# Attention edges in stretches of 640 a partition, with their ends joined by one-hot products, in a graph-attention kernel

**Profiler page.** One profiled execution on the slowest core, in us unless ns is written; L12 is line 12 of the kernel. 1 busy time (PEld: TensorE's weight loads), 2 busy tenths in 40 slices (PEclk: granted clock), 3 DMA queues, 4 the chain that ended last, 5 costly groups with the idle time before them and its releaser, 6 DMA issues.

```text
span 2557.3 us, 33957 instructions
## 1 busy us (share of the span) xinstructions
PE 1163.6 (45%) x12439; PEld 981.5 (38%) x12439; DVE 1877.1 (73%) x3127; ACT 681.3 (27%) x696; POOL 1716.6 (67%) x1690
## 2 busy tenths in 40 slices
PE   4652000001011000000104499588988989989486
PEld 2221000001001000000003255378988988889466
DVE  8887678998779989886307500158989988989556
ACT  1110004344435444443201011222222222222221
POOL 0005777777777777777777577777777777777370
PEclk9775555555555555555555555579999999999657
DMA  9502113333233333334321707112222222222101
GB/s 341 191 1 69 48 36 130 104 99 101 83 102 100 101 101 101 103 100 135 85 50 37 89 7 193 24 13 39 30 38 30 26 38 30 27 38 26 30 10 34
DMA packets 138178, 187.94 MB, mean 73 GB/s; under 512 B 77629, under 2 KB 96255, under 8 KB 131439
## 3 DMA queue, kind: packets, MB, share of 16 engines
q1 hardware_dynamic: 83958, 122.34, 14.7%
q0 software_dynamic: 54080, 63.61, 14.5%
HBM read 98.53 MB, written 87.32 MB: 73 GB/s over the span
## 4 chain that ended last, share of the span: by engine, by line
POOL 40%; DVE 29%; issue 16%; PE 12%; DMA 1%; ACT 1%; DVEq 1%; POOLq 0%; SPq 0%; ACTq 0%
POOL arena L751 36%; DVE arena L1391 13%; DVE arena L1394 9%; PE psum L1077 5%; DVE arena L2007 3%; POOL d_adseed L841 2%; DVE arena L1956 2%; PE psum L1038 2%; PE psum L1050 2%; POOL d_qseed L775 2%; PE psum L1124 1%; PE psum L1155 1%; DMA arena<-in_x 1%; DVE arena L1941 0%; PE psum L927 0%
## 5 line engine op out<-in xcount | busy, mean ns | idle before, releaser
L1391 DVE TENSOR_TENSOR arena<-arena 128x512 f32<-128x512 f32 (+17 forms) x1331 | 766.3, 615 | 214.6 <-DMA arena<-d_ac,arena 65.8
L751 POOL DMA_INDIRECT arena<-in_kv,arena x640 | 662.0, 1034 | 195.1 <-issue 195.1
L751 POOL DMA_INDIRECT arena<-d_h,arena x668 | 643.3, 963 | 203.6 <-issue 203.6
L1077 PE MATMUL psum<-arena 128*128 128x128 bf16 x10080 | 607.8, 224 | 28.7 <-issue 10.6
L1077 PEld LDWEIGHTS psum<-arena 128*128 128x128 bf16 x10080 | 597.3, 100 | 32.5 <-issue 28.2
L874 PE MATMUL psum<-arena 128*128 128x128 f32 (+3 forms) x402 | 92.0, 399 | 1027.5 <-DVEq L1467 800.6
L874 PEld LDWEIGHTS psum<-arena 128*128 128x128 f32 (+3 forms) x402 | 70.6, 207 | 1050.0 <-DVEq L1467 815.7
L1394 DVE TENSOR_SCALAR arena<-arena 128x512 bf16<-128x512 f16 (+8 forms) x1067 | 332.5, 372 | 35.1 <-DVE arena L2007 11.0
L1391 DVE TENSOR_TENSOR arena<-psum,arena 128x512 f32<-128x512 f32 (+2 forms) x179 | 141.9, 800 | 220.9 <-PE psum L1038 202.6
L751 POOL DMA_INDIRECT arena<-d_adst,arena x40 | 54.4, 1360 | 222.3 <-DVEq L1638 210.4
L1038 PEld LDWEIGHTS psum<-arena 128*128 128x128 f32 x512 | 113.7, 328 | 146.9 <-issue 110.5
(11 more groups left out here) (189 smaller groups left out, 1488.5 us busy)
## 6 DMA issues: line engine op xcount, KB each, us to landing
d_gs<-arena SPq DMA_DIRECT2D x32, 768.0 KB, 3.4
d_as<-arena SPq DMA_DIRECT2D x20, 1152.0 KB, 4.5
d_qseed<-arena SPq DMA_DIRECT2D x5, 4096.0 KB, 31.4
arena<-d_qseed SPq DMA_DIRECT2D x20, 1024.0 KB, 5.1
arena<-d_h,arena POOLq DMA_INDIRECT x668
arena<-in_kv,arena POOLq DMA_INDIRECT x640, 2.6
d_adseed<-arena SPq DMA_DIRECT2D x1, 4096.0 KB, 29.2
arena<-in_w_blocks SPq DMA_DIRECT2D x1, 2304.0 KB, 20.9
```

The source lines that it names most:

```text
L751: return pool.indirect_dma_start(out, None, table, bass.IndirectOffsetOnAxis(index[:, t:t + 1], 0))
L1077: last = nc.tensor.matmul(ps[2 + turn_of(b, m)][:, k * PICK_W:(k + 1) * PICK_W], pick_hot[m // 2 % 2][t][:, (m % 2 * BATCH + k) * P:(m % 2 ...
L1391: return V.tensor_tensor(o, a_, b_, op)
```

**Timings so far.**

| | before |
|---|---|
| three timed runs, median (lowest to highest) | 2560.63 us (2559.0 to 2561.45) |
| the profiled execution, time | 2559.14 us |
| the profiled execution, span | 2557.3 us |
| GpSimd (POOL) busy | 1716.6 us, 67% |
| VectorE (DVE) busy | 1877.1 us, 73% |
| TensorE (PE) busy | 1163.6 us, 45% |
| ScalarE (ACT) busy | 681.3 us, 27% |
| chain that ended last, by engine | POOL 40%, DVE 29%, issue 16%, PE 12% |

**Task.**

```python
def _L1_attn_ref(q, k, v, edge_index):
    qf = q.reshape(-1, NUM_HEADS, HEAD_DIM)          # 8 heads of 8
    kf = k.reshape(-1, NUM_HEADS, HEAD_DIM)
    vf = v.reshape(-1, NUM_HEADS, HEAD_DIM)
    src_idx = edge_index[0]
    dst_idx = edge_index[1]
    src = kf[src_idx]
    dest = qf[dst_idx]
    score = jnp.clip(jnp.sum(src * dest, axis=-1, keepdims=True) / SCALE, -5.0, 5.0)
    score = jnp.exp(score)
    msg = vf[src_idx] * score
    wV = jax.ops.segment_sum(msg, dst_idx, num_segments=num_seg)
    Z = jax.ops.segment_sum(score, dst_idx, num_segments=num_seg)
    x = wV / (Z + 1e-06)

t = _to_tokens(x)
t = t + _L1_attn_ref(_ln_t(t), L1_attn_k, L1_attn_v, L1_attn_edge_index)
t = t + _L1_ffn_ref(_ln_t(t), ...)                   # gating over 262,144 edges, four experts
```

**Modification.** A partition now holds one stretch of 640 edges; chunk c is columns 32c to 32c+31 of every partition. Indices are read from the sorted list in place, not by DMA from a copy. The query at the end of a chunk and the sums there are carried into the next chunk on VectorE, so only one gather of a first query is left. Each partition's last sum is carried to the following node by 64 products with one-hot matrices on TensorE (`join`), which takes the place of the read-back, the scan, `d_ac` and its 40 gathers. Chunk 0's gathers are issued as soon as the list is unpacked, ahead of the search; 12 of chunk 1's stand between the search and the scatter. Two of the gating's four counts are made on VectorE behind the join's one-hots and ahead of the nodes' sums. GpSimd's loop over the chunks is written out.

```diff
+JOIN_GROUPS = tuple((lo, lo + (hi_ - lo_) // 2) for lo_, hi_ in A_PIECES for half in (0, NT // 2)
+                    for lo in (half + lo_, half + (lo_ + hi_) // 2))
+JOIN_EACH = len(JOIN_GROUPS) // len(A_PIECES)
...
-            for out, src in ((d_asrc, a_key[1 - A_LAST][:, 0:A_W]), (d_adst, a_key[A_LAST][:, 0:A_W]), (d_adstq, list_nodes[:, 0:A_W])):
-                sp.dma_start(out.rearrange("(p j) -> p j", p=P), src.bitcast(I32)).then_inc(a_list_out, 16)
-            sp.wait_ge(cont_set, 1)
-            sp.dma_start(d_acont.rearrange("(p j) -> p j", p=P), run_cont[:, 0:A_W // A_RUN]).then_inc(cont_out, 16)
-            src_v = d_asrc.rearrange("(c p j) -> c p j", p=P, j=A_RUN)
-            dst_v = d_adst.rearrange("(c p j) -> c p j", p=P, j=A_RUN)
-            dstq_v = d_adstq.rearrange("(c p j) -> c p j", p=P, j=A_RUN)
-            seed_v = d_qseed.rearrange("(c p j) f -> c p j f", p=P, j=A_RUN)
-            out_v = d_as.rearrange("(c p j) f -> c p j f", p=P, j=A_RUN)
-
-            sp.wait_ge(a_list_out, 48)
-            for b in range(2):
-                sp.dma_start(a_sidx[b], src_v[b]).then_inc(a_idx_in[b], 16)
-                sp.dma_start(a_didx[b], dst_v[b]).then_inc(a_idx_in[b], 16)
-                sp.dma_start(a_fidx[b], dstq_v[b][:, 0:4]).then_inc(a_idx_in[b], 16)
+            sp.dma_start(d_adst.rearrange("(p j) -> p j", p=P), a_dst).then_inc(a_list_out, 16)
+            seed_v = d_qseed.rearrange("(p c j) f -> c p j f", p=P, j=A_RUN)
+            out_v = d_as.rearrange("(p c j) f -> c p j f", p=P, j=A_RUN)
...
-                    sp.dma_start(a_sidx[b], src_v[bass.ds(nxt, 1)].rearrange("c p j -> (c p) j")).then_inc(a_idx_in[b], 16)
-                    sp.dma_start(a_didx[b], dst_v[bass.ds(nxt, 1)].rearrange("c p j -> (c p) j")).then_inc(a_idx_in[b], 16)
-                    sp.dma_start(a_fidx[b], dstq_v[bass.ds(nxt, 1), :, 0:4].rearrange("c p j -> (c p) j")).then_inc(a_idx_in[b], 16)
                     sp.dma_start(q_seed[b], seed_v[bass.ds(nxt, 1)].rearrange("c p j f -> (c p) j f")).then_inc(a_seed_in[b], 16)
...
-            for b in range(2):
-                sp.wait_ge(a_rows_out[b], 16 * (A_CHUNKS // 2))
-            sp.wait_ge(cont_out, 16)
-            sp.dma_start(a_tail, d_as.rearrange("(c p j) f -> j p c f", p=P, j=A_RUN)[A_RUN - 1]).then_inc(a_tail_in, 16)
-            sp.dma_start(a_cont[0:A_F, :], d_acont[0:A_RUNS].partition_broadcast(A_F)).then_inc(a_tail_in, 16)
-            sp.wait_ge(a_car_taken, 5)
-            sp.dma_start(d_ac.rearrange("(c p) f -> p c f", p=P), a_car).then_inc(a_car_out, 16)
-
-
-            sp.wait_ge(a_car_out, 16)
+            sp.wait_ge(a_joined, len(JOIN_GROUPS))
...
+            def a_gather(c, lo=0, hi=A_RUN):
+
+                for j in range(lo, hi):
+                    gather_rows(kv[c % 2][:, j, :], io["kv"], a_src, c * A_RUN + j).then_inc(kv_in[c % 2], 16)
+
+            pool.wait_ge(a_list_set, 1)
+            a_gather(0)
             pool.wait_ge(run_set, 1)
-            pool.wait_ge(a_list_out, 48)
+            pool.wait_ge(a_list_out, 16)
             a_list_rows = d_adst.rearrange("(n j) -> n j", j=P)
...
-            def a_gather(b):
-
-                for j in range(A_RUN):
-                    gather_rows(kv[b][:, j, :], io["kv"], a_sidx[b], j).then_inc(kv_in[b], 16)
-
-            def a_gather_first(b):
-
-                gather_rows(q_first[b], d_q, a_fidx[b], 0).then_inc(kv_in[b], 16)
...
+            a_gather(1, 0, FILL)
             pool.wait_ge(pos_set, 1)
             pool.wait_ge(y_set, 1)
             pool.wait_ge(qseed_zero, 16 * (A_USED // P * CH // 8192))
@@ -787,17 +756,11 @@
                 for t in range(A_NEAR, NT):
                     scatter_q(t).then_inc(far_scattered, 16)
             pool.wait_ge(q_out, 32)
-            a_gather_first(0)
-            pool.wait_ge(a_idx_in[1], 48)
-            a_gather(1)
-            a_gather_first(1)
-            with pool.Fori(1, A_CHUNKS // 2) as it:
-                for b in range(2):
-                    pool.wait_ge(a_idx_in[b], it * 48 + 48)
-                    pool.wait_ge(a_used, it * 2 + (b - 1))
-                    pool.sem_inc(waits_carried, 1)
-                    a_gather(b)
-                    a_gather_first(b)
+            gather_rows(q_carry, d_q, q_head, 0).then_inc(q_first_in, 16)
+            a_gather(1, FILL)
+            for c in range(2, A_CHUNKS):
+                pool.wait_ge(a_used, c - 1)
+                a_gather(c)
...
-            for t in range(A_NEAR):
-                gather_rows(a_end[:, t, :], d_as, a_nodes.pos, t).then_inc(a_ends_in, 16)
-            pool.wait_ge(a_car_out, 16)
             for n, piece in enumerate(A_PIECES):
                 for t in tiles_of(piece, A_NEAR):
-                    gather_rows(a_before[:, t, :], d_ac, a_nodes.cidx, t).then_inc(a_before_in[n], 16)
+                    gather_rows(a_end[:, t, :], d_as, a_nodes.pos, t).then_inc(a_end_in[n], 16)
             with pool.If(n_far >= 1):
                 for t in range(A_NEAR, NT):
                     gather_rows(a_end[:, t, :], d_as, a_nodes.pos, t).then_inc(far_ends_in, 16)
-                    gather_rows(a_before[:, t, :], d_ac, a_nodes.cidx, t).then_inc(far_ends_in, 16)
...
+            def head_of_next():
+
+                pe.wait_ge(head_set, 1)
+                nc.tensor.matmul(ps[2][:, 129:130], ones, ln_sum[:, 1:2], start=True, stop=True)
+                nc.tensor.matmul(ps[2][:, 128:129], following, ln_sum[:, 0:1], start=True, stop=True).then_inc(head_shifted, 1)
...
+            def join():
+
+                for n, (lo, hi) in enumerate(JOIN_GROUPS):
+                    pe.wait_ge(join_set, 1 + lo // (NT // 2))
+                    if n >= 4:
+                        pe.wait_ge(a_before_set, n - 3)
+                    for t in range(lo, hi):
+                        last = nc.tensor.matmul(ps[4 + n % 4][:, (t - lo) * A_F:(t - lo + 1) * A_F], join_hot[:, t, :], a_tails, start=True, stop=True)
+                    last.then_inc(a_joined, 1)
...
-                act.wait_ge(kv_in[b], (c // 2 + 1) * 16 * (A_RUN + 1))
-                nc.scalar.copy(by_f[:, :, 0], q_first[b])
...
+            def join(_):
+                for n, (lo, hi) in enumerate(JOIN_GROUPS):
+                    act.wait_ge(a_joined, n + 1)
+                    nc.scalar.copy(a_before[:, lo:hi, :].rearrange("p i f -> p (i f)"), ps[4 + n % 4][:, 0:(hi - lo) * A_F]).then_inc(a_before_set, 1)
...
+            def row_ends():
+
+                heads, tails = a_dst.rearrange("p (c j) -> p c j", j=A_RUN)[:, 1:, 0], a_dst.rearrange("p (c j) -> p c j", j=A_RUN)[:, :-1, A_RUN - 1]
+                tt(chunk_cont[:, 1:], heads, tails, ALU.is_equal)
+                ts(q_head, a_dst[:, 0:1], float(TOKENS - 1), ALU.min)
+                step(V.tensor_copy(tail_node, a_dst[:, A_W - 1:]))
+                dve.wait_ge(head_shifted, 1)
+                step(V.tensor_copy(far_count, ps[2][:, 129:130]))
+                dve.sem_inc(far_set, 1)
+                step(tt(tail_link, tail_node, ps[2][:, 128:129], ALU.is_equal))
+                step(V.scalar_tensor_tensor(tail_node, tail_node, 1.0, tail_link, ALU.add, ALU.mult))
+                step(V.scalar_tensor_tensor(tail_node, tail_node, -1.0, node[:, 0:1], ALU.add, ALU.add))
+                step(ts(join_at, node, -1.0, ALU.mult, tail_node, ALU.add))
...
-                    for n_ in range(4):
-                        dve.wait_ge(found[1][n_], 256)
-                        for ins in count(16 * n_, 16 * n_ + 16):
-                            step(ins)
+                    for n_ in (2, 3):
+                        count_group(n_)
...
             a_lists = [k_[:, 0:A_W] for k_ in a_key]
-            step(unpack(a_lists, A_LAST, list_nodes[:, 0:A_W]))
+            unpack(a_lists, A_LAST)
             dve.sem_inc(a_list_set, 1)
-            runs(a_lists[A_LAST], A_RUN, 1)
+            far_edges()
             search_rows(a_lists[A_LAST], a_nodes, 1)
+            row_ends()
             conv_add(HALF // 2 - 1)
             n_far = dve.value_load(far_count[0:1, 0:1], min_val=0, max_val=P * A_W)
 
             dve.wait_ge(t_taken, HALF // 2)
-            dve.wait_ge(a_list_out, 48)
             layer_norm(1, 1e-5, square_a, 0, NT)
             dve.wait_ge(g_edges_in, 32)
             pack(g_key, G_W, TOKENS)
-            search_ends(a_nodes, 1, A_RUN, a_found, a_below)
+            search_ends(a_nodes, 1, a_found, a_below)
...
             def lay(c):
-                dve.wait_ge(a_idx_in[c % 2], c // 2 * 48 + 48)
-                d_ = a_didx[c % 2]
-                tt(a_nst[:, 1:], d_[:, 1:], d_[:, :-1], ALU.is_equal).then_inc(a_flags, 1)
+                d_ = a_dst[:, c * A_RUN:(c + 1) * A_RUN]
+                tt(a_nst[:, 1:], d_[:, 1:], d_[:, :-1], ALU.is_equal)
+                at_head = q_fm.rearrange("p (f j) -> p f j", j=A_RUN)[:, :, 0]
+                if c == 0:
+                    dve.wait_ge(q_first_in, 16)
```

(101 more changed lines are left out.)

87 lines of the change are left out of this document (20 added, 67 removed).

**Predicted.** GpSimd, issuing gathers about 1.25 us apart through the join, was taken to bound the part that changes. 57 + 24 + 10 - 5 = 86 us off 2560.6 gave about 2474 us, range 2460 to 2492.

**Effect.** The edit saved 3.0% of the run time.

| | before | after |
|---|---|---|
| timed runs, median (lowest to highest) | 2559.82 us (2558.4 to 2561.45) | 2482.14 us (2481.05 to 2483.26) |
| ratio, 95% interval | | 0.9695 (0.9682 to 0.9708) |
| profiled execution, time and span | 2559.14 us, 2557.3 us | 2483.26 us, 2481.5 us |
| GpSimd busy | 1716.6 us | 1670.0 us |
| VectorE busy | 1877.1 us | 1893.1 us |

The kernel is 77.7 us faster. Spans of single traces are given beside them.

A forecast was written before the change was run, and what follows sets the result against it.

The forecast's parts named there:

- The gathers of the carried sums: Behind the chunks, on the path: the 40 gathers from `d_ac` go, 1314.4 to 1371.5 us, saving 57 us.
- 19 gathers of a first query: In the chunks on GpSimd: 19 of the 20 first-query gathers go, 19 x 1.25 = 24 us saved.
- Chunk 0's gathers issued as soon as the list is there: Before the node search: GpSimd's first gathers start at 206.8 instead of 217.0 us, saving 10 us.
- VectorE later: Second sort begins some 34 us later, about a tie; with each chunk's small copies, 5 us lost waiting for used buffers.
- The counts and the one-hots: Around the join on VectorE: the two counts put ahead and the one-hots' setup are off the path.
- The strongest way to the other side: VectorE, late by 34 us, delays all gathers; chunks take 5 us more each, 2575 us; chance of slower 0.02.

**Why the prediction was right, and where its sum was off.**

The change was forecast to take the kernel from 2560.6 to 2474 us, with a range of 2460 to 2492 us. It took 2482.1 us, 77.7 us less than before. The main cause is that GpSimd, which issues indirect gathers without a pause through the attention and the join, has 59 of them less to issue: 40 of the carried sums, worth 58 us between the two kernels, and 19 of a chunk's first query, worth 23 us by the run with one gather per chunk put back. The large terms of the forecast held, so the time is no accident. The sum was about 8 us too low because one loss was too small in it and one was put at nothing.

- **The gathers of the carried sums, forecast 57 us.** They are gone, and GpSimd's lead over the kernel before grew from 14.8 us at the end of the gathers ahead of them to 73.0 us behind the search. That is 58 us, as forecast. Putting 38 gathers back cost only 40 us, since part of what they cost is won back: the last gather of the search behind them then lands 1.6 us instead of 10.5 us after its end, clear of two stores of the next stage's tables. So the term fits the step from the one kernel to the other, but it is no price of a gather alone.
- **19 gathers of a first query, forecast 24 us.** One more gather per chunk put back cost 23.2 us. Right.
- **Chunk 0's gathers issued as soon as the list is there, forecast 10 us.** GpSimd's first gather started at 206.6 instead of 217.0 us. With chunk 0's gathers behind the search again it started at 214.5 us, and the kernel took 7.6 us more. Right within what the times resolve.
- **VectorE later, forecast 5 us of waits for used buffers.** This step failed, in kind and in size. VectorE did have its positions 28 us later (34 had been forecast), but GpSimd never waited for a buffer. With chunk 0's gathers split so that VectorE had them as early as before, the kernel took 2481.2 us: lateness cost nothing. What was paid instead is that the gathers became longer. The 640 gathers of keys and values took 691.8 instead of 662.0 us, of which 14.7 us had stood in the search's gathers before, and 15 us is new. A gather that starts inside a running VectorE compare with both sources in SBUF waits for its end and takes about 0.82 us from there. Up to the end of the chunks GpSimd's lead was 21.7 us, 12 us less than the 10.4 of its earlier start and the 24 of the missing gathers together. The forecast looked at waits between gathers, and took 1.25 us for the pace of the gathers, though their mean duration before was 1034 ns, not the 940 of the rows it used.
- **What made them longer.** In the main the small VectorE operations that the change adds to each chunk to carry queries and sums over its boundary. With them left out, and all gathers and wide compares kept, the kernel took 2472.1 us, 10 us less, and what the gathers of the chunks took beyond 0.96 us each fell from 68 to 55 us in sum, against 54 us before the change. The number of wide compares is the same; what changed is how old a compare is when a gather meets it: 51 gathers of the chunks were made longer than 1 us by one before the change, 70 after it. Why these operations, of 0.19 to 0.37 us each, shift the meetings to the worse and not to the better was not settled.
- **The counts and the one-hots, forecast off the path.** VectorE had the time for them, but they hold up gathers too. The four one-hot compares lengthened four gathers by 5.3 us in sum (2.0 us of it at the last gather of the chunks); this is read from the trace alone, no run had the one-hots taken away. The two early counts lengthened two gathers by 3.1 us, and with all four counts at the end again the kernel took 2480.3 us, no difference that the times resolve. Between the chunks and the last gather of the nodes' sums GpSimd's lead fell by 6.9 us, from 21.7 to 14.8, for which the forecast had nothing.
- **The sum by the spans.** 10.4 + 23.7 (19 at the forecast pace of 1.25 us) - 12.4 in the chunks - 6.9 behind them + 58.2 through the carried sums and the search + 2.8 in the rest of the kernel, where nothing was changed, make 75.8 us. The last term was not looked into.
- **The strongest way to the other side, VectorE as the engine that all wait for, 2575 us.** It did not come. Its figure does not follow from its own terms either: 57 and 10 us less and twenty chunks of 5 us more come to about 2594 us. But it was nearer than the 2482 us tell. VectorE's waits for a chunk's data in the chunks fell from 55.6 to 9.4 us. With the sort's wide compares cut in two, the kernel before became 35 us faster (2523.9 us) and the changed one 8 us slower (2490.5 us, GpSimd waiting 29.5 us for buffers and 16.7 us for the last rows). The change spent VectorE's reserve.

**What to carry to other kernels.**

Where one engine issues gathers without a pause, a removed gather is worth its pitch, but the pitch is not the shortest gather in the timeline: take the mean, and ask which operations of VectorE lengthen the rest. An operation for which VectorE has idle time is still not free if it holds up the gathers beside it. Cut VectorE's operations with two SBUF sources short beside such a stream only while VectorE has idle time to pay for it; the same cut brought 35 us in one kernel and lost 8 us in the next. Where a load lands late at the end of a stage, look for a store beside it on the DMA engines that is needed only later: holding two such stores back brought 7 us here.

**What the runs showed of the hardware.**

- A VectorE compare of 128x1024 f32 with both sources in SBUF takes 1.22 us and can stretch a gather from 0.94 us to 1.98 us, or not touch it. It depends on which of the two began first: a compare that was less than 0.14 us old when the gather was 0.11 us old never held it up (87 of 87 gathers in the two kernels), one of 0.16 us or more always held the gather until at least 0.81 us past its own end (167 of 167). So a few operations of 0.19 to 0.37 us in each chunk, beside none of which a gather took more than 1.07 us, could add 13 us of waits.
- The compare did not wait for the gather: 35 compares that began 0.15 to 0.77 us into a gather of 0.94 us took at most 1.23 us.
- Reductions (57 gathers before) and scans or other wide operations with a source in PSUM (207 gathers before) left the gathers beside them at 0.96 us or less, and a scan of 72x2560 with both sources in SBUF, behind the chunks of the kernel before, made one last 5.92 us.
- A wide compare cut in halves of 0.69 us each made VectorE busy for 11.4 us more in the changed kernel (1904.5 against 1893.1 us), while the gathers' waits in the chunks fell from 68 to 31 us.
- The stores of two small tables (`d_h`, `d_ad`, 18.5 us of issue together) delayed the landing of a gather issued beside them: the count that needs it began 10.5 us after the gather's end, and 1.7 us after it with the stores held back.
